# Router logits in four column groups, and VectorE block transposes in place of TensorE transposes

**Profile.** One profiled execution on the slowest core, in us unless ns is written; L12 is line 12 of the kernel. 1 busy time (PEld: TensorE's weight loads), 2 busy tenths in 40 slices (PEclk: granted clock), 3 DMA queues, 4 the chain that ended last, 5 costly groups with the idle time before them and its releaser, 6 DMA issues.

```text
span 486.5 us, 11111 instructions
## 1 busy us (share of the span) xinstructions
PE 461.8 (95%) x3401; PEld 366.2 (75%) x3401; DVE 380.0 (78%) x917; ACT 325.7 (67%) x600; POOL 368.3 (76%) x377
## 2 busy tenths in 40 slices
PE   7988999999999999999999997898999999999995
PEld 4756688788788778779778856676877878878883
DVE  5598888888888988988988867749877777577754
ACT  3667766866866776686686867646676766666653
POOL 4458778778878777876976877478787777877894
PEclk9999999999999999999999998999999999999999
DMA  8041011001001101101100300052242624325241
GB/s 279 3 172 46 3 33 34 22 12 32 23 9 32 32 0 32 32 0 32 32 0 11 138 1 2 3 174 77 101 124 76 181 67 146 101 99 163 65 166 44
DMA packets 20750, 31.64 MB, mean 65 GB/s; under 512 B 3636, under 2 KB 9844, under 8 KB 20596
## 3 DMA queue, kind: packets, MB, share of 16 engines
q1 hardware_dynamic: 19856, 29.77, 19.5%
q10 hardware_dynamic: 868, 1.54, 1.0%
HBM read 28.95 MB, written 2.36 MB: 64 GB/s over the span
## 4 chain that ended last, share of the span: by engine, by line
PE 56%; POOL 16%; issue 9%; DVE 8%; ACT 5%; DMA 4%; SPq 1%; ACTq 0%; POOLq 0%; DVEq 0%
PE bank L536 14%; PE bank L538 12%; PE bank L537 12%; POOL keys L499 11%; PE bank L585 8%; PE bank L601 7%; POOL hid_lo L504 2%; DMA keys<-routes 2%; DVE r_lo L1087 1%; DVE keys L1384 1%; ACT r_hi L849 1%; ACT probs L849 1%; DMA keys<-in_wq 1%; DVE hid_lo L1087 1%; DMA routes<-probs 1%
## 5 line engine op out<-in xcount | busy, mean ns | idle before, releaser
L499 POOL TENSOR_TENSOR keys<-keys 128x512 f32<-128x512 f32 x64 | 88.7, 1394 | 30.9 <-DVE keys L1384 24.5
L1087 DVE TENSOR_TENSOR r_lo<-bank,r_hi 128x512 fp32r<-128x512 f32 x128 | 84.4, 675 | 25.2 <-ACT r_hi L849 24.4
L430 POOL TENSOR_TENSOR hid_lo<-pt_raw,hid_hi 128x512 fp32r<-128x512 f32 x48 | 61.5, 1296 | 33.3 <-ACT hid_hi L849 33.3
L849 ACT ACTIVATE keys<-bank 128x512 f32<-128x512 f32 x128 | 75.0, 601 | 12.1 <-PE bank L538 4.8
L849 ACT ACTIVATE r_hi<-bank 128x512 fp32r<-128x512 f32 x128 | 69.1, 598 | 19.7 <-PE bank L601 19.7
L536 PE MATMUL bank<-ct_hi,m_hi 128*128 128x256 f32 x256 | 78.7, 307 | 2.6 <-DVE m_lo L1087 1.2
L536 PE MATMUL bank<-r_hi,b_hi 128*128 128x256 f32 x256 | 73.3, 286 | 3.1 <-DVE r_lo L1087 3.1
L536 PEld LDWEIGHTS bank<-ct_hi,m_hi 128*128 128x128 f32 x256 | 48.6, 190 | 34.7 <-issue 33.1
L538 PE MATMUL bank<-r_lo,b_hi 128*128 128x256 f32 x256 | 73.1, 286 | 0.0
L537 PE MATMUL bank<-r_hi,b_lo 128*128 128x256 f32 x256 | 73.1, 286 | 0.0
L537 PE MATMUL bank<-ct_hi,m_lo 128*128 128x256 f32 x256 | 72.3, 282 | 0.0
(11 more groups left out here) (157 smaller groups left out, 1120.2 us busy)
## 6 DMA issues: line engine op xcount, KB each, us to landing
keys<-routes SPq DMA_DIRECT2D x128, 128.0 KB, 3.0
ctr<-in_ctx_t SPq DMA_DIRECT2D x16, 128.0 KB, 2.2
xt<-in_x_t SPq DMA_DIRECT2D x16, 128.0 KB, 2.2
craw<-in_ctx SPq DMA_DIRECT2D x16, 128.0 KB, 2.1
out_x<-out_sb SPq DMA_DIRECT2D x8, 256.0 KB, 2.9
xall<-in_x SPq DMA_DIRECT2D x1, 1536.0 KB, 6.4
keys<-in_w_gate SPq DMA_DIRECT2D x1, 576.0 KB, 3.5
keys<-in_wq SPq DMA_DIRECT2D x2, 256.0 KB, 4.0
```

What stands on the lines that cost most here:

```text
L430: nc.gpsimd.tensor_tensor(turned_part(pt_lo, r, half), turned_part(pt_raw, r, half), turned_part(pt_hi, r, half), ALU.subtract).then_inc(p ...
L499: nc.gpsimd.tensor_tensor(at, at, ring[:, n, :], ALU.mult).then_inc(scaled, 1)
L849: copy = lambda dst, src: nc.scalar.activation(dst, src, ACT.Copy)
L1087: sub = lambda dst, a, b: nc.vector.tensor_tensor(dst, a, b, ALU.subtract)
```

**Old kernel.**

| | before |
|---|---|
| median of 3 runs | 489.25 us (489.02 to 491.08) |
| the profiled execution's time | 488.26 us |
| its span | 486.5 us |
| TensorE (PE) busy | 461.8 us, 95% |
| VectorE (DVE) busy | 380.0 us, 78% |
| GpSimd (POOL) busy | 368.3 us, 76% |
| ScalarE (ACT) busy | 325.7 us, 67% |
| PE busy in 355 to 374 us and in 450 to 469 us | 19.00 of 19 us each |
| POOL, DVE, ACT busy in 355 to 374 us | 15.24, 14.48, 13.04 us |
| granted TensorE clock in all stretches from 320 us on | 1.00 of full speed |

**Task.**

```python
x = x + xattn(layernorm(x), ctx_1024, ctx_1024, mask, ...)
h = layernorm(x).reshape(-1, 128)                    # 4096 tokens

scores = sigmoid(h @ gate_w.T)                       # 4096 x 16, float32
topk_w, topk_idx = top_k(scores, 2)
topk_w = topk_w / (topk_w.sum(-1, keepdims=True) + 1e-20) * 2.5
route = zeros((T, 16)).at[arange(T)[:, None], topk_idx].set(topk_w)

g = einsum('th,ehm->etm', h, w_gate)
u = einsum('th,ehm->etm', h, w_up)
eo = einsum('etm,emh->eth', silu(g) * u, w_down)
x = x + einsum('te,eth->th', route, eo) + (silu(h @ ws_gate) * (h @ ws_up)) @ ws_down
```

**Patch.** The gate weights become the stationary operand, padded with zeros from 16 to 32 columns. Each of the quad's four 128-token tiles is the moving operand of one matmul that writes to 32 partitions of its own of one PSUM bank. VectorE transposes that 128x128 tile in blocks of 32x32, which gives the tokens on partitions, 32 columns to a tile. The tokens on a partition are others than before, and the routing tile has the same layout, so a second VectorE block transpose turns the weights. The transposes on TensorE, the ScalarE copy and its store are gone; SyncE issues the store as four transfers of 16 partitions each.

```diff
-        gw_t = sb("gw_t", [P, EXPERTS])
+        gw_t = sb("gw_t", [P, HALF])
...
-        route_f = xt[:].rearrange("p a (k t) -> p (a k) t", t=P)
-        route_fill = route_f[:, :, EXPERTS:P]
+        route_flat, route_t, logit_t = [xt[:].rearrange("p a t -> p (a t)")[:, P * k:P * k + P] for k in range(3)]
+        route_f = route_flat.rearrange("p (k e) -> p k e", e=HALF)
+        route_fill = route_f[:, :, EXPERTS:HALF]
...
+            def store_route(quad):
+                sp.wait_ge(route_turned, quad + 1)
+                for j in range(4):
+                    sp.dma_start(routes[bass.ds(quad, 1), :, j * P:(j + 1) * P].rearrange("q e t -> (q e) t"),
+                                 route_t[j * HALF:j * HALF + EXPERTS, :]).then_inc(route_stored, 16)
...
             def quad_body(quad, first):
+                store_route(quad + 1)
                 route_ready(quad + 1)
...
             def logits(quad, into):
                 pe.wait_ge(x2_f_made, quad + 1)
                 for k in range(4):
-                    last = nc.tensor.matmul(into[:, k * EXPERTS:(k + 1) * EXPERTS], x2_f[:, k * P:(k + 1) * P],
-                                            gw_t[:], start=True, stop=True)
+                    last = nc.tensor.matmul(into[k * HALF:(k + 1) * HALF, 0:P], gw_t[:],
+                                            x2_f[:, k * P:(k + 1) * P], start=True, stop=True)
                 last.then_inc(logit_done, 1)
-
-            def turn_route(quad, into):
-                pe.wait_ge(route_made, quad + 1)
-                for k in range(4):
-                    last = nc.tensor.transpose(into[:, k * P:(k + 1) * P], route_f[:, k, :], ident[:])
-                last.then_inc(route_turned, 1)
...
                 if n == BLOCKS - 1:
-                    if ahead:
-                        pe.wait_ge(route_copied, quad + 2)
                     three(route_bank[:], wg_hi[:, n, :], wg_lo[:, n, :], hi, lo).then_inc(gate_done, 1)
...
-                    if n == 6 and ahead >= 1:
-                        turn_route(quad + 1, route_bank)
...
-                route_out(0, bank[1])
...
-            def route_out(quad, src):
-                act.wait_ge(route_turned, quad + 1)
-                at_least(act, route_stored, 16 * quad)
-                copy(route_t, src[0:EXPERTS, :]).then_inc(route_copied, 1)
-                if isinstance(quad, int) and quad == 0:
-                    return
-                act.wait_ge(route_copied, quad + 1)
-                act.dma_start(routes[bass.ds(quad, 1)].rearrange("q e t -> (q e) t"), route_t).then_inc(route_stored, 16)
...
-                z = src[:, 0:4 * EXPERTS].rearrange("p (t e) -> p t e", e=EXPERTS)
                 dve.wait_ge(logit_done, quad + 1)
+                nc.vector.transpose(logit_t, src[:, 0:P]).then_inc(logit_turned, 1)
+                dve.wait_ge(logit_turned, quad + 1)
+                z = logit_t.rearrange("p (t e) -> p t e", e=HALF)[:, :, 0:EXPERTS]
...
-                at_least(dve, route_turned, quad)
                 nc.vector.scalar_tensor_tensor(route_f[:, :, 0:EXPERTS], picked_in(home), TOP_SCALE,
                                                best_inv[:].unsqueeze(2).to_broadcast([P, 4, EXPERTS]), ALU.mult, ALU.mult
                                                ).then_inc(route_made, 1)
+                dve.wait_ge(route_made, quad + 1)
+                at_least(dve, route_stored, 64 * quad)
+                nc.vector.transpose(route_t, route_flat).then_inc(route_turned, 1)
```

More of the change, by code:

```diff
@@ L173, in xattn_moe_kernel @@
         xn2 = probs[:, 0].rearrange("p h k -> p (h k)")[:, 0:QT].rearrange("p (n d) -> p n d", n=4)
-        route_t = probs[:, 1].rearrange("p h k -> p (h k)")[0:EXPERTS, 0:QT]
         x2_bank, route_bank = bank[6], bank[5]
@@ L219, in xattn_moe_kernel @@
         x2_f_made, x2_hi_made, x2_lo_made = sem("x2_f_made"), sem("x2_hi_made"), sem("x2_lo_made")
-        logit_done, logit_step, logit_made, silu_of_logit = sem("logit_done"), sem("logit_step"), sem("logit_made"), sem("silu_of_logit")
-        top_step, route_made, route_turned, route_copied = sem("top_step"), sem("route_made"), sem("route_turned"), sem("route_copied")
+        logit_done, logit_turned, logit_step, logit_made, silu_of_logit = sem("logit_done"), sem("logit_turned"), sem("logit_step"), sem("logit_made"), sem("silu_of_logit")
+        top_step, route_made, route_turned = sem("top_step"), sem("route_made"), sem("route_turned")
         fill_made, zero_made, route_filled = sem("fill_made"), sem("zero_made"), sem("route_filled")
@@ L279, in _ @@
             sp.dma_start(bo_col[:], bo.rearrange("(d a) -> d a", a=1)).then_inc(small_in, 16)
-            sp.dma_start(gw_t[:], gate_t).then_inc(small_in, 16)
+            sp.dma_start(gw_t[:, 0:EXPERTS], gate_t).then_inc(small_in, 16)
             sp.wait_ge(b_done, 4)
@@ L299, in _ @@
             sp.dma_start(wd_raw[0:MID, 1024:1152], ws_down).then_inc(ffn_in[3], 16)
+            def store_route(quad):
[3 more added lines that the diff above has]
+                                 route_t[j * HALF:j * HALF + EXPERTS, :]).then_inc(route_stored, 16)
             def route_ready(quad):
-                sp.wait_ge(route_stored, 16 * (quad + 1))
+                sp.wait_ge(route_stored, 64 * (quad + 1))
             def load_spread(quad, n):
@@ L320, in quad_body @@
                     load_spread(quad + 1, n)
-            sp.wait_ge(route_copied, 1)
-            sp.dma_start(routes[0:1].rearrange("q e t -> (q e) t"), route_t).then_inc(route_stored, 16)
+            store_route(0)
             sp.wait_ge(ffn_lo_made, 4)
@@ L351, in _ @@
             nc.gpsimd.memset(minus_half[:], -0.5).then_inc(zero_made, 1)
+            nc.gpsimd.memset(gw_t[:, EXPERTS:HALF], 0.0).then_inc(zero_made, 1)
             step(nc.gpsimd.memset(quarter_of[:], 1.0))
@@ L357, in _ @@
             pool.wait_ge(consts_made, 2)
-            pool.wait_ge(zero_made, 2)
+            pool.wait_ge(zero_made, 3)
             def causal_tiles():
@@ L749, in last_group @@
                                      start=True, stop=True)
+                pe.wait_ge(zero_made, 3)
                 logits(0, bank[5])
@@ L757, in last_group @@
                 probs_by_ctx(group, 1, 1, last_pv_bank[1])
-                pe.wait_ge(r_lo_made, 8 * group + 3)
-                turn_route(0, bank[1])
             first_frame()
@@ L767, in _, with gate_up @@
             last_group()
-            def gate_up(quad, odd, n, ahead=True):
+            def gate_up(quad, odd, n):
                 hi, lo = x2_hi[:, odd, :], x2_lo[:, odd, :]
                 if n == BLOCKS - 1:
-                    if ahead:
-                        pe.wait_ge(route_copied, quad + 2)
                     three(route_bank[:], wg_hi[:, n, :], wg_lo[:, n, :], hi, lo).then_inc(gate_done, 1)
@@ L811, in quad_body @@
                         pe.wait_ge(r_lo_made, 8 * GROUPS - 3)
-                        pe.wait_ge(route_copied, 1)
-                    gate_up(quad, odd, n, ahead > 0)
+                    gate_up(quad, odd, n)
                     if first and n == 1:
@@ L1068, in quad_body @@
                         logit_silus(quad + 1, x2_bank)
-                    if n == 6 and ahead >= 1:
-                        route_out(quad + 1, route_bank)
                     if n in (3, 4, 5, 6) and ahead == 2:
```

**Predicted.** TensorE was taken to bound the experts' stage. Savings of 1.2 us a quad, 8.4 us for seven, plus 1.5 us after attention made 9.9 us; less about 2 us not arriving, 489.25 - 7.9 gave 481.4 us, between 477.5 and 486.

**Outcome.** About level: a run takes 0.41% more time than it did.

| | before | after |
|---|---|---|
| median | 489.51 us (487.80 to 491.38, 20 runs) | 491.16 us (490.53 to 493.86, 20 runs) |
| ratio to before, 95% interval | | 1.0041 (1.0027 to 1.0055) |
| profiled execution's span | 486.5 us | 490.6 us |
| TensorE, VectorE busy | 461.8, 380.0 us | 462.2, 385.9 us |
| ScalarE, GpSimd busy | 325.7, 368.3 us | 318.5, 367.5 us |

The account below looks back on a forecast made before the run.

Parts of the forecast that it names:

- TensorE sets the pace of the experts' stage, so what leaves its stream leaves the time: Experts' stage: TensorE's matmuls mostly run without a gap, GpSimd has 3 to 4 us free in 19; TensorE's savings shorten the time.
- The 2 us that the forecast set aside: Experts' stage: about 2 us of 9.9 us would not arrive as GpSimd and the silu, product and scaling chain near TensorE's pace.
- TensorE's own savings: Per quad after quad 0: logits fall from 0.81 to an estimated 0.4 us, and routing transposes of 0.43 us vanish.
- ScalarE's copy and store ahead of the last normalised tile: Before the next input's turn: ScalarE loses a copy and DMA issue, cutting TensorE's 0.43 us wait; counted as 0.4 us a quad.
- 1.5 us at the end of attention: End of attention: removing the routing transpose, TensorE's wait for it and ScalarE's copy starts the experts earlier, saving 1.5 us.
- VectorE's added work: Each quad: two 128x128 transposes, estimated 0.2 us each, against over 4 us free on VectorE; a block's product waits behind them.
- The strongest way to a slower kernel: VectorE's transposes, 0.4 us a quad, delay products TensorE awaits, and four-part stores hold up loads: 492 us; chance of slower 0.04.
- the stores in four parts: SyncE's queue, slower case: they hold up spread loads, so GpSimd waits over 1 us more a quad than TensorE saves.

Follow-up runs that it names:

- the repaired one: New kernel with the block transpose of the logits written to unused columns of the same PSUM bank instead of SBUF: 487.45 us, ratio 0.9951 to the old kernel.

**Why the prediction was wrong.**

**The main cause.** The change was made to shorten TensorE's stream, and in the experts' stage that stream was not what set the time. The pace was set by GpSimd and VectorE holding each other up: a quad (512 tokens) has waits of GpSimd for VectorE's products of 4.5 us in the old kernel (0.8 of it through ScalarE, below) and 4.8 us in the new one. The change also moved the logits that VectorE reads from PSUM to SBUF. One 128x64 operation went by this from 0.22 to 1.24 us at the median, because it ran only once GpSimd's current operation had ended; the product of the next block, and GpSimd with it, came later, and one wait of GpSimd's grew from 1.23 to 1.89 us. With the turned logits kept in PSUM, and nothing else altered, that wait was 1.23 us again and the kernel took 487.45 us in place of 491.16; with the logits of the old kernel copied to SBUF, and nothing else altered, it took 497.22 in place of 489.43. Where the two VectorE operands lie thus decides between a gain of 0.5% and a loss of 0.4%. The two added block transposes are in the kernel of 487.45 us too, so they are not what cost the time.

The Trainium skill, "SBUF — State Buffer", section "Who interferes with whom", says that a VectorE instruction with two SBUF inputs and a GpSimd instruction that reads SBUF exclude each other, that a VectorE instruction in a two-port mode excludes GpSimd too, and that the later one waits out the earlier in full; with at most one SBUF input and no two-port mode there is no conflict. The traces agree: the 128x64 operation with two SBUF inputs ended 0.08 us behind GpSimd's operation (429.95 and 429.87), and with one of the inputs in PSUM it took 224 ns in all eight quads.

**Step by step.**

- *TensorE sets the pace of the experts' stage, so what leaves its stream leaves the time.* This is the step that failed. Putting four transposes (0.43 us) back into each of seven quads of the new kernel left six quads at 125.3 us. The forecast took it from TensorE busy for 19.00 of 19 us and from GpSimd's 3 to 4 us free in 19. But GpSimd's free time was not spare: it was waiting for VectorE's products, in the new kernel 1.67 + 1.89 + 1.23 us of a quad of 20.75. The 1.89 and the 1.23 us stand behind a VectorE operation that itself waited for GpSimd; the 1.67 us at the turn of the quad stand behind work on the next input, none of which was held. Once VectorE's two-input splits (the subtractions that make the low part of the hidden values) were replaced by memsets, the quad without the change took 20.02 us, where it had taken 20.5 to 21.0. The 2 us that the forecast set aside for other engines coming closer to the pace were far too few, as they were already at it.
- *TensorE's own savings: 0.4 us for the logits, 0.43 us for the routing transposes.* The sizes were right: the logits' step went from 0.81 to 0.35 us and the transposes vanished, together 0.9 us. Four transposes put back cost the new kernel's quads nothing; where the splits had been taken out, the change as a whole was worth 0.77 us a steady quad, and 5.5 us in all with what it saves elsewhere (483.30 against 477.76).
- *ScalarE's copy and store ahead of the last normalised tile, 0.4 us a quad.* The size was near, the path was wrong. TensorE's wait at the turn of the next input did not shrink: 0.29 to 0.72 us before in the steady quads, 0.76 to 0.81 us after, and with a like copy put back on ScalarE it became 1.29 us while the quad stayed at 20.7 us. But in the old kernel's trace the copy and the store's issue also held up the silu of block 7, and through it a product that GpSimd waited 0.81 us for. That wait is gone in the new kernel, and the one behind it grew from 1.23 to 1.67 us, so by an estimate from these waits GpSimd gained 0.4 us a quad here and lost 0.7 us to the held logit operation (1.23 to 1.89). Its quad went from 20.53 to 20.75 us, and with the turned logits in PSUM to 20.08. The price of the issue rests on the trace; the copy alone, put back, cost nothing clear (492.19 us against 491.16, intervals overlapping).
- *1.5 us at the end of attention.* This arrived, for GpSimd: from quad 0's logits to its first scaling took 28.34 us before and 26.77 after, and over all eight kernels 28.3 to 29.2 us in the three with the old routing and 26.6 to 27.0 us in the five with the new one. Its stretch over the eight quads then grew by 2.9 us (160.37 to 163.25).
- *VectorE's added work, 0.2 us for each transpose, fits into its free time.* The transposes took 0.31 us each, and they did fit: with the turned logits in PSUM both were there and GpSimd's waits in the middle of the quad were all 1.23 us, as before. The term that was missed is the two operations behind the first transpose, which now read SBUF. A mean share of 78% for VectorE did not show that the stretch between two products is a stretch that GpSimd waits for.
- *The strongest way to a slower kernel* named VectorE delaying products, which is what happened, but let TensorE be the one that waits and priced it at 0.4 us. The other half of it, the stores in four parts, played no part: GpSimd shows no wait for a spread load in the new kernel, and 4.0 us of them in the old, three waits in all.

**Why slower and not just equal.** This stays open. In the two profiles GpSimd finished its last split 2.8 us later in the new kernel: 1.5 us from a dip of the granted clock at 40 to 45 us, ahead of anything that the change touches, less 1.6 us gained at the end of attention, and 2.9 us lost in the quads. Then, over 483.3 to 485.5 us, the granted clock was 0.50, the 1.2 GHz level: matmuls 0.43 us apart in place of 0.23, about 1.2 us over six of them, where the old kernel's trace stayed at 1.00. TensorE had stood without work for 2.37 us just before (1.51 in the old kernel), but with four transposes put back it stood so for 2.35 us and the clock stayed at 1.00, so that gap alone is not the cause. Over the timed runs whose clock is on record the mean granted clock was 0.991 in the old kernel (28 runs) and 0.987 in the new one (20 runs). By an estimate from these, time at the lower level accounts for up to 1.7 us more in the new kernel, which is as much as the 1.65 us between the medians. Why its clock was lower no run shows. The gain that did not come, 7.9 us, is far larger than this, and so is the 3.7 us between logits in SBUF and in PSUM, at mean clocks of 0.987 and 0.986.

The Trainium skill, "Trainium Kernel Development and Optimization", section "Performance Expectations", calls matmul busy time "a bad metric for how close a kernel is to roofline, because matmuls are pipelined". The traces agree: TensorE showed 39.28 us busy of 40 (400 to 440 us) in the old kernel, and 40.00 of 40 with VectorE's splits gone, while the quad went from 20.49 and 20.65 us to 20.02 us.

**What to carry to other kernels.**

Before an engine is called the pace, add time to it or take time from it and look at the period: 0.43 us put back on TensorE cost nothing here although it was 95% busy (38.10 of 40 us). When work moves to VectorE beside a busy GpSimd, count where its operands lie, not only its elements: a 128x64 operation with its inputs in SBUF cost up to one whole GpSimd operation (1.3 us), and with one of them in PSUM 0.22 us. Look for waits of one fixed length (here 1.23 us, in the old kernel, the new one and the repaired one): here they marked a loop between two engines, and work taken off a third engine outside that loop was worth nothing. Before a piece of work is called free because one engine's wait does not move with it, look at every engine that waits behind it: here ScalarE's copy and store held a product for GpSimd, and TensorE's wait did not show it.

**What the runs showed of the hardware that was not expected.**

- The single-source VectorE operation is held too: the 128x64 compare-and-scale, SBUF to SBUF, took 1.30 us once in the new kernel (322.97 to 324.27, GpSimd's operation 322.94 to 324.23) and 1.05 us at the median with the copied logits. In the other seven quads of the new kernel it took 0.34 to 0.43 us, and there too it ended about 0.05 us behind an operation of GpSimd's (407.93 and 407.88, 428.68 and 428.63), so what it takes from SBUF when nothing holds it is not shown. From PSUM it took 0.22 us.
- Four fp32 matmuls of 32 stationary columns and 128 moving ones in four column groups (eight instructions in the trace) held TensorE's stream for 0.35 us; the old form, 128 stationary columns and 16 moving, held it for 0.81 us.
- A 32x32-block transpose of 128x128 fp32 on VectorE took 0.31 us, from PSUM and from SBUF alike.
